# Moving weight scales, group-wise stack loads and index and norm work in a mixer kernel

### What does this kernel compute?

```python
def retention_block(x):                       # two layers
    for i in range(2):
        p = layer_norm(x) @ proj_w[i] + proj_b[i]
        q, k, v, xo = split(p, 4)             # 16 heads of 8
        ret = (einsum('bhld,bhmd->bhlm', q, k) * decay) @ v
        x = x + (ret * silu(xo)) @ reto_w[i] + reto_b[i]
        x = x + gelu(layer_norm(x) @ ffn1_w[i] + ffn1_b[i]) @ ffn2_w[i] + ffn2_b[i]
    return layer_norm(x)

def attention(x):                             # causal softmax, 16 heads of 8
    q, k, v = (einsum('btd,hdk->bhtk', x, W) for W in (Wq, Wk, Wv))
    return softmax(causal(q @ k.T / sqrt(8))) @ v @ Wo.T + bo

def experts(x):                               # 2 of 8 experts for each token
    weights, indices = top_k(softmax(x @ gate_w), 2)
    return sum of weights * (silu(x @ w1[e]) * (x @ w3[e])) @ w2[e]

x = x + retention_block(norm(x))              # x: 4 sequences x 512 tokens x 128, float32
x = x + experts(norm(x))
x = x + attention(norm(x))
x = x + experts(norm(x))
```

### What does the change do?

In the first feed-forward, `weight_scales` is taken out of sequence 2 and called behind tile 1 of layer 1's retention. The six loads of a sequence's stacks become six for each of the four head groups, each group with its semaphore; for sequences 1 to 3 a group waits until the exponentials of the sequence before have gone three steps (`PACE`) past that group's start. In the expert passes VectorE works out the row places (`idf`), SyncE reads row and expert from one code, and VectorE reads the next expert's number a tile earlier. Norm factors ahead of attention and ahead of the last expert pass are worked out on VectorE, for sequences 2 and 3 within the exponentials of sequence 0, as are their normalizations on ScalarE; the subtractions for the first sequence's third parts move to VectorE too, and `second_part` of sequences 2 and 3 is called two steps ahead of the end of a sequence. Left out below: declarations and the second buffer of `nrm`.

```diff
 LEAD = 2
+PACE = 3
...
                 if s >= 2:
-                    sp.wait_ge(st_in[b], 7 * 16 * (s // 2))
+                    for g in range(NG):
+                        sp.wait_ge(st_in[b][g], 6 * 16 * (s // 2))
...
-                if s >= 2:
-                    sp.wait_ge(ex_ps, NV * (s - 1))
-                for u in range(NP3):
-                    r = slice(NP3 * HD * u, NP3 * HD * (u + 1))
-                    for stack, which, first in ((qst, 0, 0), (kst, 1, u)):
-                        part = parts_dram[b, which, first:first + NP3].rearrange("i p n -> (i p) n")
-                        sp.dma_start(stack[r, b, :], part.rearrange("(k h) n -> k (h n)", h=H)).then_inc(st_in[b], 16)
-                sp.dma_start(qst[KQ:KQ + NP3, b, :], qst[KQ + 8:KQ + 8 + NP3, b, :]).then_inc(st_in[b], 16)
+                for g in range(NG):
+                    if s >= 1:
+                        sp.wait_ge(ex_ps, NV * (s - 1) + GV * g + PACE)
+                    if g == 0:
+                        sp.dma_start(qst[KQ:KQ + NP3, b, :],
+                                     qst[KQ + 8:KQ + 8 + NP3, b, :]).then_inc(st_zero[b], 16)
+                    o = slice(g * HG * L, (g + 1) * HG * L)
+                    for u in range(NP3):
+                        r = slice(NP3 * HD * u, NP3 * HD * (u + 1))
+                        for stack, which, first in ((qst, 0, 0), (kst, 1, u)):
+                            part = parts_dram[b, which, first:first + NP3].rearrange("i p n -> (i p) n")
+                            part = part.rearrange("(k h) n -> k (h n)", h=H)
+                            sp.dma_start(stack[r, b, o], part[:, o]).then_inc(st_in[b][g], 16)
...
                         sp.wait_ge(ids_sb, k - XB + 1)
-                    row = sp.value_load(offt[0:1, n:n + 1], min_val=0, max_val=SPARE)
+                    code = sp.value_load(codes[0:1, n:n + 1], min_val=0, max_val=E * SPARE + E - 1)
+                    expert = sp.snap(code % E)
+                    row = sp.snap(code // E)
...
-                def w2_load(n):
+                    return expert
+                def w2_load(n, e):
...
                         sp.wait_ge(m2_ps, k - WB2 + 1)
-                    e = sp.value_load(ewt[0:1, n:n + 1], min_val=0, max_val=E - 1)
...
                 sp.wait_ge(rows_out, 16 * PICKS * NT * (m + 1))
-                for n in range(AHEAD):
-                    rows_in(n)
+                expert = [rows_in(n) for n in range(AHEAD)]
                 for n in range(NTL):
-                    w2_load(n)
+                    w2_load(n, expert[n])
                     if n + AHEAD < NTL:
-                        rows_in(n + AHEAD)
+                        expert.append(rows_in(n + AHEAD))
...
+                pool.wait_ge(q3_sb, s)
...
             def scatter_outs(k):
-                n = k % NTL
-                pool.wait_ge(x_in[k % XB], 16 * (k // XB + 1))
...
                     pool.wait_ge(y_out[k % YB], 16 * (k // YB))
-                s1, token = xb[:, k % XB, D:D + 1], xb[:, k % XB, D + 1:XROW]
-                link(nc.gpsimd.tensor_scalar(idf[:, :], s1, ownp[:, n:n + 1], token, ALU.is_equal, ALU.add))
-                nc.gpsimd.tensor_scalar(ids[:, k % YB:k % YB + 1], idf[:, :], const[:, C_PAD + k % YB:C_PAD + k % YB + 1],
+                pool.wait_ge(idf_sb, k + 1)
+                nc.gpsimd.tensor_scalar(ids[:, k % YB:k % YB + 1], idf[:, k % YB:k % YB + 1], const[:, C_PAD + k % YB:C_PAD + k % YB + 1],
...
             for m in range(2):
-                if m == 1:
-                    norm_factors(A + 2 * SEQ - 1)
...
                 if m == 0:
-                    norm_factors(A)
-                    norm_factors(A + 1)
-                    part_rests(0)
-                    norm_factors(A + 2)
                     part_rests(1)
-                    norm_factors(A + 3)
...
+            def mean_factors(b):
+                first_guess(b)
+                better_guess(b)
+                better_guess(b)
+                better_guess(b)
+                factor_times_mean(b)
+            def first_guess(b):
+                dve.wait_ge(stats_sb, b + 1)
+                if b >= 2:
+                    dve.wait_ge(xn_act, b - 1)
+                v, y = (nrm[:, b % 2, k, :] for k in range(2))
+                link(nc.vector.tensor_scalar(v, mvr[:, b % 2, :, 1], EPS, None, ALU.add))
+                link(nc.vector.tensor_scalar(y.bitcast(I32), v.bitcast(I32), -0.5, float(0x5f3759df),
+                                             ALU.mult, ALU.add))
+            def better_guess(b):
+                v, y, z = (nrm[:, b % 2, k, :] for k in range(3))
+                link(nc.vector.tensor_tensor(z, y, y, ALU.mult))
+                link(nc.vector.scalar_tensor_tensor(out=z, in0=z, scalar=-0.5, in1=v, op0=ALU.mult, op1=ALU.mult))
+                link(nc.vector.scalar_tensor_tensor(out=y, in0=z, scalar=1.5, in1=y, op0=ALU.add, op1=ALU.mult))
+            def factor_times_mean(b):
+                y, w = nrm[:, b % 2, 1, :], nrm[:, b % 2, 3, :]
+                nc.vector.scalar_tensor_tensor(out=w, in0=y, scalar=-1.0, in1=mvr[:, b % 2, :, 0], op0=ALU.mult,
+                                               op1=ALU.mult).then_inc(nrm_sb, 1)
+            def row_sums(s):
+                for k in range(TPS):
+                    ins = nc.vector.bn_stats(str_[:, k, :], X[:, TPS * s + k, :])
+                link(ins)
+            def first_rests():
+                wait_front(dve, "k", A)
+                nc.vector.tensor_tensor(qkt_att, qkf[:, :, :], qkp[:, 0, :, :], ALU.subtract).then_inc(qt_sb, 1)
+                dve.wait_ge(q2_sb, 1)
+                nc.vector.tensor_tensor(qkp[:, 2, :, :], qkt_att, qkp[:, 1, :, :], ALU.subtract).then_inc(q3_sb, 1)
...
                         largest_weight((t - TPS) // 2)
+                    if layer == 1 and t == 1:
+                        weight_scales()
...
                             largest_weight(E - 2 + s)
-                        if s == 2:
-                            weight_scales()
...
                 nc.vector.tensor_scalar(ewt, ev, float(E - 1), None, ALU.min)
-                link(nc.vector.tensor_scalar(offt, tb, float(P), float(SPARE), ALU.mult, ALU.min))
-                nc.vector.tensor_scalar(ownp, offt, const[:, C_P:C_P + 1], None, ALU.add).then_inc(tables, 1)
+                link(nc.vector.tensor_scalar(tb, tb, float(P), float(SPARE), ALU.mult, ALU.min))
+                nc.vector.tensor_scalar(ownp, tb, const[:, C_P:C_P + 1], None, ALU.add)
+                nc.vector.scalar_tensor_tensor(out=codes, in0=tb, scalar=float(E), in1=ewt, op0=ALU.mult,
+                                               op1=ALU.add).then_inc(tables, 1)
...
             def experts(m):
-                def expert_weights(n):
+                def expert_of(n):
+                    return dve.value_load(ewt[0:1, n:n + 1], min_val=0, max_val=E - 1)
+                def row_places(n):
+                    k = m * NTL + n
+                    dve.wait_ge(x_in[k % XB], 16 * (k // XB + 1))
+                    if k >= YB:
+                        dve.wait_ge(ids_sb, k - YB + 1)
+                    s1, token = xb[:, k % XB, D:D + 1], xb[:, k % XB, D + 1:XROW]
+                    nc.vector.tensor_scalar(idf[:, k % YB:k % YB + 1], s1, ownp[:, n:n + 1], token, ALU.is_equal,
+                                            ALU.add).then_inc(idf_sb, 1)
+                def expert_weights(n, e):
...
                         dve.wait_ge(m1_sb, k - 1)
-                    e = dve.value_load(ewt[0:1, n:n + 1], min_val=0, max_val=E - 1)
...
                         dve.wait_ge(m2_up, c + 1)
-                        for k in range(TPS):
-                            ins = nc.vector.bn_stats(str_[:, k, :], X[:, TPS * s + k, :])
-                        link(ins)
-                        mean_variance(LAYERS * SEQ + s)
+                    if m == 0 and s < 2:
+                        row_sums(s)
+                        mean_variance(A + s)
+                        mean_factors(A + s)
...
                 tile_tables(m)
-                expert_weights(0)
+                expert_weights(0, expert_of(0))
+                e = expert_of(1)
...
                     if n + 1 < NTL:
-                        expert_weights(n + 1)
+                        expert_weights(n + 1, e)
+                    if n + 2 < NTL:
+                        e = expert_of(n + 2)
+                    row_places(n)
...
                     combine(s)
+                    if m == 0 and s == 1:
+                        first_rests()
...
                             spread_values(s + 1, 0)
+                        if s == 0 and v in (3, 11):
+                            row_sums(2 + v // GV)
+                            mean_variance(A + 2 + v // GV)
+                        if s == 0 and v in (5, 13):
+                            first_guess(A + 2 + v // GV)
+                            better_guess(A + 2 + v // GV)
```

(39 more changed lines are left out.)

### What did one profiled run look like?

The page is one execution under the profiler, slowest core; times in us unless marked ns, Lnnn a source line. Parts: engine busy times, 40 slices in busy tenths (PEclk is TensorE's granted clock), DMA queues, the critical chain, the costliest instruction groups (busy, mean ns, idle before and its releaser), DMA issues. The chain is left out here.

```text
span 947.0 us, 19447 instructions
## 1 busy us (share of the span) xinstructions
PE 654.9 (69%) x6492; PEld 449.2 (47%) x6492; DVE 582.2 (61%) x1765; ACT 344.0 (36%) x597; POOL 356.8 (38%) x674
## 2 busy tenths in 40 slices
PE   2688784587885311999914589888778972499990
PEld 0345453244554311999912134444434441398990
DVE  7978833688925580666751477667458734366663
ACT  2223242333352411444405035545444561243430
POOL 1323321124352374677746300111311323367771
PEclk9799998799997555999966579989889995699995
DMA  9201299211120011555534710420420000254544
GB/s 227 83 23 46 83 185 165 67 45 49 43 62 1 17 51 49 158 156 152 158 110 111 161 24 3 104 46 8 119 48 9 19 18 12 76 164 129 164 136 142
DMA packets 100035, 81.02 MB, mean 86 GB/s; under 512 B 7516, under 2 KB 91932, under 8 KB 99196
## 3 DMA queue, kind: packets, MB, share of 16 engines
q1 hardware_dynamic: 95152, 70.18, 30.8%
q0 software_dynamic: 4544, 9.38, 2.9%
q10 hardware_dynamic: 240, 0.20, 0.1%
HBM read 54.56 MB, written 23.20 MB: 82 GB/s over the span
## 5 line engine op out<-in xcount | busy, mean ns | idle before, releaser
L1264 DVE TENSOR_REDUCE rmax<-PA 128x1 f32<-128x512 f32 (+3 forms) x256 | 120.4, 489 | 88.0 <-PE PA L1978 81.3
L756 POOL DMA_INDIRECT outs_dram<-va,ids x78 | 96.4, 1236 | 56.7 <-DVE va L1204 30.9
L741 POOL DMA_INDIRECT rows_dram<-va,idx x64 | 63.8, 997 | 104.5 <-DVE va L1147 86.7
L1935 PE MATMUL PC<-ffn_w,pm 128*128 128x128 f32 x624 | 88.3, 285 | 11.1 <-DMA ffn_w<-in_w 10.7
L1705 PE MATMUL P<-const,xn 128*128 128x128 f32 x92 | 18.7, 340 | 98.0 <-ACT xn L1487 32.8
L1978 PE MATMUL PA<-kst,qst 96*128 96x512 bf16 (+3 forms) x256 | 84.6, 336 | 0.0
L1935 PEld LDWEIGHTS PC<-ffn_w,pm 128*128 128x128 f32 x624 | 76.3, 193 | 14.7 <-DMA ffn_w<-in_w 13.9
L1194 DVE SCALAR_TENSOR_TENSOR pm<-PB,invb,decay 128x512 f32<-128x512 f32 x78 | 58.1, 745 | 38.0 <-ACT decay L1552 36.9
L1976 PE MATMUL PA<-mqb,idb 128*128 128x128 bf16 x256 | 60.7, 238 | 28.7 <-DMA qst<-qst 14.7
L1544 ACT ACTIVATE kv_b<-P 128x256 f16<-128x256 f16 x78 | 29.9, 383 | 132.4 <-PE P L1914 132.4
L1976 PEld LDWEIGHTS PA<-mqb,idb 128*128 128x128 bf16 x256 | 25.6, 100 | 90.2 <-issue 40.8
(11 more groups left out here) (241 smaller groups left out, 1491.8 us busy)
## 6 DMA issues: line engine op xcount, KB each, us to landing
ffn_w<-in_w SPq DMA_DIRECT2D x78, 256.0 KB, 2.9
rows_dram<-wall SPq DMA_DIRECT2D x1, 8385.0 KB, 50.7
X<-in_w SPq DMA_DIRECT2D x32, 256.0 KB, 2.9
proj_w<-rows_dram SPq DMA_DIRECT2D x78, 65.0 KB
qst<-parts_dram SPq DMA_DIRECT2D x12, 384.0 KB
kst<-parts_dram SPq DMA_DIRECT2D x12, 384.0 KB
parts_dram<-qkp SPq DMA_DIRECT2D x16, 256.0 KB, 2.6
X<-in_x SPq DMA_DIRECT2D x8, 256.0 KB, 4.5
```

Source lines behind the costliest of these rows:

```text
L741: nc.gpsimd.indirect_dma_start(out=rows_dram, out_offset=bass.IndirectOffsetOnAxis(ap=idx[:, t, r:r + 1], axis=0), in_=xrow[:, t, :], in_o ...
L756: nc.gpsimd.indirect_dma_start(out=outs_dram, out_offset=bass.IndirectOffsetOnAxis(ap=ids[:, k % YB:k % YB + 1], axis=0), in_=ysb[:, k % Y ...
L1264: nc.vector.tensor_reduce(rmax[:, i, h % HG:h % HG + 1], PA[:, n % 2, 0:(i + 1) * P], AX_X, ALU.max).then_inc(pair_sb[n % 2], 1)
L1935: ins = mm(PC[:, k % 2, 0:D], eT[:, k % 2, f, :], w2b[k % WB2][:, f, :], start=f == 0, stop=f == FB - 1)
```

### How fast was the old version?

| what | before |
|---|---|
| median of three runs | 947.39 us (946.0 to 948.69) |
| the profiled execution's own time | 948.85 us |
| its span in the profile | 947.0 us |
| TensorE matmul busy | 654.9 us (69%) |
| VectorE busy | 582.2 us (61%) |
| ScalarE busy | 344.0 us (36%) |
| GpSimd busy | 356.8 us (38%) |

### What happened to the run time?

| | before | after |
|---|---|---|
| median on this chip | 946.69 us (944.77 to 948.69, 4 runs) | 905.07 us (904.11 to 908.63, 4 runs) |
| profiled execution, own time | 948.85 us | 904.89 us |
| its span | 947.0 us | 903.0 us |
| mean granted clock of TensorE | 0.856 | 0.872 |

A forecast was written before the change was run, and what follows sets the result against it. The prediction took three waits with TensorE idle to carry the change: 13.5 - 1 + 16.5 + 4 - 2 = 31 us off, so 916 us, between 905 and 929, with faster at 0.96.

The forecast's parts named there:

- the index work priced as a tail: Behind each expert pass: last scatters finish about 1.5 us earlier with this work off GpSimd; nothing put inside the passes.
- The maxima's wait: First feed-forward: VectorE's add moves up with the scales behind retention tile 1; gain about 13.5 us, less perhaps 1.
- Ahead of attention: Between expert pass and attention: stack loads about 6 us earlier, first head group's wait shorter by 10.5; together about 16.5.
- The norm factors: Ahead of attention: one sequence's factors take GpSimd 4.95 us; VectorE ran the same kind of chain in 2.2.
- the two subtractions: Ahead of attention, for the first stacks: 2.12 us each on GpSimd, about 1.2 us on VectorE.
- The first stack load to the first product: Ahead of attention: waiting for one group of four heads takes 7 to 8 us, not 18.2; gain 10.5.
- VectorE in attention's first sequence: Two sequences' sums and factors, about 7 us, go to VectorE, which paces row maxima at times: cost about 2 us.
- The last norm factors: Ahead of the last expert pass, worked out on VectorE: gain 2.5 us.
- the two ways named for a slower end: Late scales starving retention's weight rounding and stack loads stalling score groups, both together: about 955 us, slower at 0.02.
- weight rounding starved by the late scales: Layer 1's retention: the late scales hold up weight rounding tile after tile; one of two conditions for about 955 us.
- A stall of TensorE for stack loads at each score group: Attention: loads cut into four times as many transfers stall each score group; other condition for about 955 us.

The follow-up runs named there:

- the last two kernels: The changed kernel with the second parts of sequences 2 and 3 put back behind the values, with whole loads (915.53 us) and alone (904.66 us).

### Why it came out faster than forecast

The time fell by 41.6 us, from 946.7 to 905.1, and not by 31. The main cause is the three waits that the change takes away, in about equal parts by the trace: 14.4 us around VectorE's wait for the weight maxima in the first feed-forward; 13.7 us between the first expert pass and attention, 10 of them because the row maxima start on the first quarter of the stacks; and 12.3 us in the two expert passes, where GpSimd no longer works out the row places (the output row of each row of a tile). Another 12.1 us in attention's middle were won, from a cause that stays open, and 7.0 lost in attention's first sequence. Two gains of 24.4 us that nobody had put down, partly made up for by a smaller gain ahead of attention and the larger loss in its first sequence, left the time at the lower end of the range that was given, 905 to 929; that it lies inside is in part luck.

**The failed step: the index work priced as a tail.** The prediction gave the index work that leaves GpSimd 1.5 us behind each expert pass, for earlier last scatters, and nothing inside the passes, without a reason. Behind the passes about 1.0 and 0.6 us came; inside them 12.3. In the trace of before GpSimd spends on each tile 1.24 us on the scatter, 0.40 on the row places, 0.29 on making them integers, and some 0.3 waiting for these: 2.2 us. From one scatter to the next it takes about 2.4 us (2.38 when late), and VectorE's results come every 2.40 us. That left it hardly any room to catch up after a delay. Its places also let SyncE reuse a row buffer, and SyncE's load of the next second expert matrix (w2) stands behind that. The chain ends at TensorE, whose waits for this matrix were 10.7 us, and which was busy 96% of a stretch of the first pass (76.7 us of 80). With the places on VectorE the waits are 2.2 us, and TensorE is busy 99%.

The timeline of before shows the chain once, in the second pass: late scatter, places, row load, matrix load, product.

```profile
853.87 1.45 POOL L756 DMA_INDIRECT outs_dram<-va,ids  x1 [3.52 <-DVE va L1204]
...
855.87 0.29 POOL L752 TENSOR_SCALAR ids<-idf,const 128x1 int32<-128x1 f32 x1
...
857.28 0.34 SPq L588 DMA_DIRECT2D proj_w<-rows_dram  x1
...
858.39 0.39 SPq L595 DMA_DIRECT2D ffn_w<-in_w  x1
...
861.13 1.82 PE L1935 MATMUL PC<-ffn_w,pm 128*128 128x128 f32 x8 [2.28 <-DMA ffn_w<-in_w]
...
861.32 1.07 POOL L756 DMA_INDIRECT outs_dram<-va,ids  x1 [0.38 <-POOL ids L752]
```

The kernel after has the same delay at the same tile: in both, the first scatter shown comes 3.27 us after VectorE's result, where it was 0.76 us one tile earlier. What delays it, the traces don't show. Before, the next three scatters were still 3.5 us behind their results. After, the third is 1.5 us behind, and TensorE waits 1.04 us for the matrix:

```profile
816.32 1.04 POOL L763 DMA_INDIRECT outs_dram<-va,ids  x1 [3.54 <-DVE va L1262]
...
822.11 1.04 POOL L763 DMA_INDIRECT outs_dram<-va,ids  x1 [0.28 <-POOL ids L759]
...
822.34 1.16 PE L2009 MATMUL PC<-ffn_w,pm 128*128 128x128 f32 x8 [1.04 <-DMA ffn_w<-in_w]
```

Putting the places alone back on GpSimd cost 18.8 us (922.65 against 903.85 on one chip), with 12.9 us of TensorE's waits back; by the traces the passes are 15.8 us longer. Giving SyncE its second register read back cost the passes at most 2.6 us. So GpSimd's work can pace the passes, and SyncE's second read by itself doesn't. How much of the 12.3 us the places alone were worth is not shown: put back, they took 614 ns a tile where they had taken 396, and before the change SyncE, too, had hardly any room, with row loads 2.33 us apart when it was late.

**The maxima's wait: right, and in part a matter of the chip.** 12.5 us were forecast for moving the scales behind the second retention tile, and 14.4 came. With the scales alone put back, on another chip, VectorE's wait was 5.3 us, and the time about 5 us above a kernel without the pacing of the loads, 3 to 4 of them where the scales are. There the 8.4 MB write issued ahead of the maxima's gather took 45.2 us, and 50.7 here; the maxima's own 4 KB write landed within 0.2 us of it in both. The new place has little room: the reduction came at 173.30, 3.1 us after the maxima had landed, and in another execution of the same code it waited 0.24 us for them.

**Ahead of attention: right in kind, with one part smaller.** The norm factors gave 2.65 us (combine to normalization 8.7 to 6.0), as forecast, and the two subtractions take 1.23 us each on VectorE, as forecast, where GpSimd took 2.12. The first stack load to the first product took 8.1 us (7 to 8 forecast, 18.2 before). When the first sequence had to wait for all its stacks again, this took 18.4 us, and the time rose by 14.9 us over a kernel without pacing on one chip. The loads went out 3.7 us earlier after the pass and not 6: the last scatters gave 1.0 us and not 1.5, and between the write of the parts and the first load of them there are now 3.85 us and not 2.24, of which 0.87 is the load of zero rows, which now goes ahead. 13.7 us came where 16.5 had been put.

**VectorE in attention's first sequence: mis-sized.** The sums and factors of two sequences were put at 2 us and the stretch grew by 7.0. VectorE's busy time there rose from 63.3 to 70.0 us, about as much as the stretch, so by the trace nearly all of the added work came through; no run takes these sums alone away. TensorE's waits for it (total, times, longest) before and after:

```profile
PE PA L1976 <- DVE rmax L1264: 6.6, 14, 2.1
```

```profile
PE PA L2051 <- DVE rmax L1328: 11.8, 18, 2.7
```

**Attention's middle: not foreseen.** Nothing was put on the stretch from the output add of sequence 0 to that of sequence 2, and it fell by 12.1 us. Before, ScalarE's 12 KB transfer of the negated maxima went out behind five of the next sequence's stack loads, and the product that needs it came 12.5 us later:

```profile
607.09 0.32 SPq L551 DMA_DIRECT2D qst<-parts_dram  x1
...
608.86 0.73 ACTq L1633 DMA_DIRECT2D qst<-decay  x1
...
621.37 0.29 PE L1998 MATMUL PB<-mkb,idb 128*128 128x128 bf16 x2 [2.62 <-DMA qst<-decay]
```

TensorE stood idle for the maxima twice, 7.2 us together, and the granted clock was 0.66 over the ten microseconds from 620, between the levels of 1.2 and 2.4 GHz. Over the whole stretch it was 0.92 before and 0.99 after, and TensorE was busy 105.8 and 100.6 us with the same 904 products. After the change the same transfer goes out ahead of the loads, and TensorE never waits for it:

```profile
586.57 0.73 ACTq L1703 DMA_DIRECT2D qst<-decay  x1
...
588.69 0.45 SPq L561 DMA_DIRECT2D qst<-parts_dram  x1
```

The Trainium skill, page "DMA: Bandwidth & Descriptors", section "Queues, rings and completion order", states that ScalarE's and SyncE's queues run on the same 16 DMA engines and that a semaphore's increment lands only after every earlier write of its DMA engine, whichever queue it came from. The trace of before agrees: a transfer of 12 KB was 12.5 us under way behind five loads of another queue. Which part of the change shortened the stretch is open. Leaving out the pacing, loading whole stacks for the later sequences, and making the second bfloat16 parts as early as before each left the middle at 116 to 118 us (128.6 before). Only with whole loads and the old place of the second parts together did a wait for the maxima come back in the middle (3.7 us), in one execution, the longest of its four. The order of the transfers doesn't explain that wait: the maxima went out behind two of six whole loads there, and behind two of six with whole loads alone, where nothing waited.

**The rest.** The last norm factors gave 2.7 us (2.5 forecast). The start of the kernel, untouched, was 4.5 us longer in the execution after, which is spread. Of the two ways named for a slower end, weight rounding starved by the late scales left little mark: VectorE waited 0.46 us for the first scaled weight and never for a later one. In the execution with the row places put back on GpSimd it waited 2.1 us, and layer 1's retention took 4.8 us longer. A stall of TensorE for stack loads at each score group doesn't show in attention's first sequence or middle.

### What carries over to other kernels?

A stage in which TensorE is 96% busy can still be held up by another engine. Add up each engine's work for one tile with the short waits inside it; where a second engine needs nearly the tile's time, it can't catch up after a delay, so price work that leaves it inside the stage and not only at the tail. When a large load stands ahead of a first product, let that product wait for the part that it reads. Work laid onto an engine "in its gaps" should be priced in full until a wait view shows that nobody waits for that engine there.

### What did the runs show of the hardware?

The same 8.4 MB write took 50.1 to 50.9 us in the first pair of traces and on the chip of the last two kernels, and 44.5 to 47.3 us on two other chips, so a wait behind it was 13.7 us on one chip and 5.3 on another. GpSimd's operation on 128x1 values took 396 ns in the kernel before and 614 ns in the changed kernel with only this operation put back, and its scatter issue 1,236 ns before and 1,055 after. The Trainium skill, page "SBUF — State Buffer", section "Who interferes with whom", states that VectorE and GpSimd share a pair of ports under a lock held for whole instructions; longer small operations fit that, and no run here isolates it.
